# Zero rows no longer awaited by the first fetches, another order of loads, and new instruction orders on five engines

**Trace summary.** How to read it: one execution, slowest core, us unless ns; L and a number is a source line. 1 busy time by engine, 2 the same in 40 slices (tenths; PEclk the granted TensorE clock), 3 DMA queues, 4 the chain that set the end, 5 groups by cost and what they waited for, 6 DMA issues and landing times.

```text
span 396.9 us, 7038 instructions
## 1 busy us (share of the span) xinstructions
PE 305.2 (77%) x2012; PEld 264.2 (67%) x2012; DVE 218.5 (55%) x825; ACT 221.8 (56%) x521; POOL 138.6 (35%) x151
## 2 busy tenths in 40 slices
PE   8998407970260099998889699679889998889995
PEld 6766406550150099998889689679779886668885
DVE  4997203870020059674434447467347899768535
ACT  2765101620100067695444354568678999979993
POOL 2107770057777200005546556542616250000000
PEclk9999755996565579999999999899969999869999
DMA  7931110022122120001222236221215802033332
GB/s 235 345 155 47 54 50 13 1 68 74 55 68 67 48 54 2 0 2 41 78 78 69 75 86 217 76 64 42 68 32 164 246 9 81 26 87 79 86 98 81
DMA packets 28933, 31.97 MB, mean 81 GB/s; under 512 B 6736, under 2 KB 22226, under 8 KB 28768
## 3 DMA queue, kind: packets, MB, share of 16 engines
q1 hardware_dynamic: 24576, 23.06, 20.4%
q0 software_dynamic: 4320, 8.47, 6.5%
HBM read 19.95 MB, written 12.01 MB: 81 GB/s over the span
## 4 chain that ended last, share of the span: by engine, by line
PE 53%; another core or an unknown queue 15%; issue 11%; ACT 11%; DVE 7%; DMA 2%; SPq 0%; DVEq 0%; POOL 0%; ACTq 0%; POOLq 0%
PE PS L539 14%; PE PS L547 7%; PE PS L482 4%; PE PS L490 3%; PE PS L510 3%; PE PS L442 3%; PE PS L474 2%; PE PS L468 2%; PE PS L626 2%; ACT L1971 2%; PE PS L525 2%; PE PS L574 2%; PE PS L500 2%; ACT XT L1971 2%
## 5 line engine op out<-in xcount | busy, mean ns | idle before, releaser
L2377 POOL DMA_INDIRECT yc_scratch<-YS,XS x71 | 72.2, 1017 | 122.2 <-ACT YS L1907 103.4
L539 PE MATMUL PS<-XG,XT 128*128 128x128 f32 x568 | 73.5, 281 | 0.1
L539 PEld LDWEIGHTS PS<-XG,XT 128*128 128x128 f32 x568 | 69.4, 198 | 0.5 <-issue 0.2
L1284 DVE COPY XT<-WE 128x512 f32 x71 | 30.6, 435 | 58.3 <-PE PS L539 44.6
L547 PE MATMUL PS<-WE,HHE 128*128 x284 | 43.1, 287 | 13.7 <-DVE HHE L1272 12.5
L547 PEld LDWEIGHTS PS<-WE,HHE 128*128 128x128 f32 x284 | 37.6, 197 | 16.8 <-issue 16.4
L2370 POOL DMA_INDIRECT xs_scratch<-XA,POS x32 | 31.5, 986 | 45.4 <-DVE POS L1173 36.2
L482 PE MATMUL PS<-WB,EP 128*128 128x128 f32 x128 | 20.2, 324 | 31.3 <-DVE EP L1087 29.9
L482 PEld LDWEIGHTS PS<-WB,EP 128*128 128x128 f32 x128 | 19.2, 236 | 34.5 <-DVE EP L1087 32.7
L1900 ACT ACTIVATE EP<-PS 128x256 f32<-128x256 f32 x71 | 26.1, 385 | 28.1 <-PE PS L539 17.6
L2370 POOL DMA_INDIRECT xs_scratch<-XB,POS x32 | 31.2, 976 | 9.8 <-issue 9.8
(11 more groups left out here) (197 smaller groups left out, 649.2 us busy)
## 6 DMA issues: line engine op xcount, KB each, us to landing
XS<-xs_scratch SPq DMA_DIRECT2D x71, 65.0 KB
XB<-yc_scratch SPq DMA_DIRECT2D x8, 512.0 KB, 4.4
WE<-in_we SPq DMA_DIRECT2D x1, 3072.0 KB, 15.5
S<-in_w SPq DMA_DIRECT2D x10, 256.0 KB
X<-in_x SPq DMA_DIRECT2D x8, 256.0 KB, 5.4
out<-X SPq DMA_DIRECT2D x8, 256.0 KB, 2.2
XB<-in_w SPq DMA_DIRECT2D x6, 256.0 KB
yc_scratch<-YS,XS POOLq DMA_INDIRECT x71
```

The lines of the kernel that those rows point to most:

```text
L539: m = e.matmul(PS[k][:, f * 128:(f + 1) * 128], WC[:, u % 4, f * 128:(f + 1) * 128], XG[:, g % 2, j * 128:(j + 1) * 128], start=True, stop ...
L1284: e.tensor_copy(WC[:, u % 4, :], WE[:, bass.ds(reg[u // 4][u % 4], 512)]).then_inc(s_wc, 1)
L2377: e.indirect_dma_start(out=yc, out_offset=bass.IndirectOffsetOnAxis(ap=XS[:, g % 4, j, 128:129].bitcast(U32), axis=0), in_=YS[:, u % 8, :] ...
```

**Timings so far.**

| what | value |
|---|---|
| time, median of 3 runs | 397.16 us (394.47 to 398.62) |
| the profiled execution: its time, its span | 398.69 us, 396.9 us |
| TensorE matmul busy | 305.2 us (77%) |
| ScalarE busy | 221.8 us (56%) |
| VectorE busy | 218.5 us (55%) |
| GpSimd busy | 138.6 us (35%) |
| mean granted TensorE clock | 0.879 of full speed |

**Computes.**

```python
xn = layernorm(x)
f = xn @ W.T + b                                   # layer 0, attention
s = softmax(f @ f.T + 0.01 * clip(|i - j|, 0, 10)) @ f
scores, indices = top_k(sigmoid(xn @ router_w.T + routing_bias), 2)
shared = (silu(xn @ shared_gate.T) * (xn @ shared_up.T)) @ shared_down.T
g = silu(shared + sum of two experts' (silu(xn @ gate_w) * (xn @ up_w)) @ down_w, weighted)
x = x + s * g
xn = layernorm(x)                                  # layer 1
w = heads(xn @ Wqkv.T)
Pi = softmax over heads(sum(w_normed ** 2) * temp)
s = -(w * Pi) / (1 + sum(Pi_norm * w * w)) @ Wout.T + bout
sel = argmax(softmax(gelu(xn[last row] @ Wp1 + bp1) @ Wp2 + bp2))   # one expert for a sequence
g = silu(xn + 0.3 * ((gelu(xn @ W1[sel] + b1[sel]) @ W2[sel] + b2[sel]) @ Wo + bo))
x = x + s * g
```

**Change tried.** SyncE loads chunk 1 of x ahead of the weights WA and chunk 2 ahead of WB. The fetches wait for the zero rows from unit FULL (17) on and not from unit 0 on. The warming matmuls at the start are 32 and not 48. The results of chunks 3 to 6 are collected ahead of the loads of layer 1's chosen weights, and the first stores come later. On GpSimd, `scat(0)` stands ahead of the scatters of the last two tiles. The lists of TensorE, VectorE and ScalarE are in another order with other PSUM buffers; the same calls are made. The diff, cut to its core (of the TensorE list the first stage, of the ScalarE list the last):

```diff
-WARM = 48
+WARM = 32
...
             load_x(0)
             e.dma_start(C[:, 0:129], D["consts"][:, 0:129]).then_inc(d_id, 16)
+            load_x(1)
             e.dma_start(WA[:, :], D["wa"]).then_inc(d_wa, 16)
-            load_x(1)
+            load_x(2)
             e.dma_start(WB[:, :], D["wb"]).then_inc(d_wb, 16)
-            for c in range(2, 5):
+            for c in range(3, 5):
                 load_x(c)
...
                 if u == 0:
                     e.wait_ge(s_experts, 1)
-                    e.wait_ge(d_fill, 16 * (NE + 1))
                     e.wait_ge(d_disp[0], 16 * 2 * NTS[0])
                 if u == FULL:
+                    e.wait_ge(d_fill, 16 * (NE + 1))
                     e.wait_ge(d_disp[1], 16 * 2 * NTS[1])
...
+            collect(3)
+            collect(4)
+            collect(5)
+            collect(6)
             expert1(0)
...
             expert1(4)
-            collect(3)
-            collect(4)
-            collect(5)
-            collect(6)
             expert1(5)
             collect(7)
-            store(0)
-            store(1)
...
             expert1(14)
+            expert1(15)
+            store(0)
+            store(1)
             store(2)
             store(3)
-            expert1(15)
...
             disp(29)
+            scat(0)
             disp(30)
             disp(31)
-            scat(0)
             scat(1)
```

More of the change, by code:

```diff
@@ L301, in store, with ends @@
                             X[:, 4 * c:4 * c + 4, :].rearrange("p (b i) d -> p b (i d)", b=2)).then_inc(d_out, 16)
[L303 to L307, removed]
+            def ends():
+                e.wait_ge(s_ends, 1)
+                for i in range(NE):
+                    end = nc.values_load(CI[0:1, i:i + 1], engines=(mybir.EngineType.SP,), min_val=0, max_val=ROWS - 128,
+                                         skip_runtime_bounds_check_because="an expert's last row lies ahead of the next one's first")
+                    e.dma_start(xs[bass.ds(end, 128), :], ZB[:, :]).then_inc(d_fill, 16)
+            ends()
             fetch(0)
@@ L792, in _ @@
-            down_e(9, 3, s_xg, 4)
-            gate_up(11, 0)
+            features(0, 1)
+            features(1, 2)
+            gate(0, 3)
+            gate(1, 4)
+            turn_in(1, 5)
+            up(0, 6)
+            turn_in(2, 7)
+            up(1, 0)
+            features(2, 1, s_f, 1)
+            features(3, 3, s_sg, 1)
+            turn_f(0, 2)
+            down(0, 4, s_sg, 2)
+            turn_in(3, 5)
+            features(4, 7)
+            features(5, 6)
+            scores(0, 0)
@@ new lines, in _ @@
+            features(6, 1, s_f, 3)
+            features(7, 3, s_f, 4)
+            scores(1, 2)
+            turn_in(4, 4, s_sh, 1)
+            gate(2, 5)
+            features(8, 7, s_f, 5)
+            features(9, 6, s_f, 6)
+            up(2, 1, s_f, 7)
+            turn_f(1, 3, s_f, 8)
+            turn_f(2, 4)
+            gate(3, 5, s_sg, 3)
+            ranks(0, 3, s_ft, 2)
+            up(3, 4, s_ft, 3)
+            turn_f(3, 1, s_hh, 3)
+            gate(4, 5, s_sg, 4)
+            up(4, 1, s_ft, 4)
@@ new lines, in _ @@
+            gate(5, 5, s_sg, 5)
+            down(1, 3, s_places, 1)
+            turn_f(4, 4)
+            up(5, 1, s_hh, 5)
+            gate(6, 5, s_sg, 6)
+            up(6, 7)
+            down(2, 6)
+            turn_in(5, 3, s_sh, 2)
+            gate(7, 4, s_ft, 5)
+            turn_in(6, 1)
+            up(7, 5, s_sg, 7)
+            features(10, 6, s_sh, 3)
+            features(11, 7, s_hh, 7)
+            turn_in(7, 3)
+            features(12, 1)
+            gate(8, 6, s_f, 11)
+            up(8, 7, s_f, 12)
@@ new lines, in _ @@
+            down(3, 4, s_sg, 8)
+            features(13, 3, s_xt, 8)
+            features(14, 5)
+            gate(9, 1, s_f, 13)
+            features(15, 6, s_sg, 9)
+            up(9, 7, s_hh, 9)
+            gate(10, 4, s_sh, 4)
+            up(10, 3, s_f, 14)
+            down(4, 5, s_f, 15)
+            gate(11, 1, s_sg, 10)
+            up(11, 6, s_f, 16)
+            gate(12, 7)
+            up(12, 4, s_sg, 11)
+            gate(13, 3, s_hh, 11)
+            ranks(1, 5, s_sh, 5)
+            down(5, 1, s_sg, 12)
@@ new lines, in _ @@
+            up(13, 7, s_sg, 13)
+            turn_f(5, 6)
+            turn_f(6, 4, s_hh, 13)
+            gate(14, 3, s_sg, 14)
+            down(6, 1, s_sh, 6)
+            up(14, 5, s_places, 2)
+            gate(15, 7)
+            up(15, 6, s_ft, 6)
+            turn_f(7, 4, s_ft, 7)
+            unit_rows(3, s_sg, 15)
+            down(7, 1, s_sh, 7)
+            scores(2, 7, s_sg, 16)
+            scores(3, 5)
+            turn_p(0, 6)
+            turn_p(1, 4, s_ft, 8)
+            scores(4, 0, s_nm, 1)
@@ new lines, in _ @@
+            mix(0, 1, s_sh, 8)
+            turn_p(2, 2, s_nm, 2)
+            scores(5, 3, s_experts, 1)
+            turn_p(3, 7, s_nm, 3)
+            mix(1, 6)
+            scores(6, 5, s_nm, 4)
+            turn_p(4, 4)
+            scores(7, 0, s_nm, 5)
+            turn_p(5, 2, s_pt, 3)
+            mix(2, 3, s_nm, 6)
+            scores(8, 7, s_pt, 4)
+            mix(3, 1, s_s, 1)
+            mix(4, 5, s_nm, 7)
+            turn_p(6, 6, s_s, 2)
+            mix(5, 0, s_nm, 8)
+            turn_p(7, 4)
@@ new lines, in _ @@
+            mix(6, 3, s_s, 3)
+            turn_p(8, 7, s_nm, 9)
+            mix(7, 1, s_s, 4)
+            scores(9, 2)
+            scores(10, 5, s_s, 5)
+            mix(8, 6)
+            scores(11, 0, s_s, 6)
+            scores(12, 4)
+            turn_p(9, 3, s_s, 7)
+            turn_p(10, 7)
+            scores(13, 1, s_s, 8)
+            scores(14, 2, s_nm, 10)
+            turn_p(11, 5, s_nm, 11)
+            turn_p(12, 0, s_nm, 12)
+            mix(9, 6, s_s, 9)
+            scores(15, 4, s_nm, 13)
@@ new lines, in _ @@
+            turn_x(0, 3)
+            turn_p(13, 7, s_pt, 11)
+            mix(10, 1, s_nm, 14)
+            gate_up(0, 2, s_nm, 15)
+            mix(11, 5)
+            turn_x(1, 6, s_s, 10)
+            gate_up(1, 4, s_nm, 16)
+            gate_up(2, 3)
+            gate_up(3, 0, s_pt, 13)
+            down_e(0, 1, s_s, 11)
+            down_e(1, 7, s_pt, 14)
+            turn_x(2, 6, s_xg, 2)
+            down_e(2, 2)
+            down_e(3, 5, s_s, 12)
+            gate_up(4, 4)
+            gate_up(5, 3)
@@ L794, in _ @@
+            gate_up(6, 1, s_ys, 1)
+            down_e(4, 0)
+            gate_up(7, 7, s_ys, 2)
+            gate_up(8, 6)
+            down_e(5, 2, s_ys, 3)
+            down_e(6, 5, s_ys, 4)
+            turn_x(3, 4)
+            down_e(7, 3)
+            down_e(8, 0, s_ys, 5)
+            gate_up(9, 1)
+            gate_up(10, 7)
+            gate_up(11, 2, s_ys, 6)
+            down_e(9, 6)
             down_e(10, 5, s_ys, 7)
-            gate_up(12, 6)
-            gate_up(13, 4, s_ys, 8)
@@ L810, in _ @@
[L810 to L824, removed]
-            gate_up(25, 0, s_ys, 21)
@@ new lines, in _ @@
+            gate_up(14, 2)
+            gate_up(15, 5, s_ys, 11)
+            down_e(13, 3, s_ys, 12)
+            turn_x(4, 4)
+            down_e(14, 0, s_s, 13)
+            down_e(15, 1, s_pt, 15)
+            gate_up(16, 7, s_ys, 13)
+            gate_up(17, 6)
+            turn_x(5, 2)
+            gate_up(18, 3, s_ys, 14)
+            down_e(16, 5)
+            down_e(17, 4)
+            gate_up(19, 0, s_ys, 15)
+            down_e(18, 1, s_ys, 16)
+            gate_up(20, 7)
+            down_e(19, 6)
@@ new lines, in _ @@
+            gate_up(21, 2)
+            turn_x(6, 5, s_ys, 17)
+            down_e(20, 3)
+            gate_up(22, 4, s_ys, 18)
+            down_e(21, 1, s_ys, 19)
+            gate_up(23, 0)
+            down_e(22, 6, s_ys, 20)
+            gate_up(24, 7)
+            down_e(23, 2)
+            turn_x(7, 5)
+            gate_up(25, 3, s_ys, 21)
+            down_e(24, 1, s_ys, 22)
+            gate_up(26, 4)
+            down_e(25, 6, s_ys, 23)
+            gate_up(27, 0)
+            down_e(26, 2, s_ys, 24)
@@ new lines, in _ @@
+            gate_up(28, 7)
+            down_e(27, 5)
+            turn_x(8, 1, s_ys, 25)
+            gate_up(29, 3)
+            down_e(28, 6, s_ys, 26)
+            gate_up(30, 4)
+            down_e(29, 2, s_ys, 27)
+            gate_up(31, 0)
+            down_e(30, 5, s_ys, 28)
+            turn_x(9, 7)
+            gate_up(32, 1)
+            down_e(31, 6, s_ys, 29)
+            gate_up(33, 3)
+            gate_up(34, 2, s_ys, 30)
+            down_e(32, 4)
+            down_e(33, 5, s_ys, 31)
@@ new lines, in _ @@
+            turn_x(10, 0)
+            down_e(34, 7, s_xg, 10)
+            gate_up(35, 6, s_ys, 32)
+            gate_up(36, 1)
+            gate_up(37, 3)
+            down_e(35, 4, s_ys, 33)
+            gate_up(38, 2)
+            gate_up(39, 5, s_ys, 34)
+            down_e(36, 7, s_ys, 35)
+            gate_up(40, 0)
+            gate_up(41, 6)
```

(508 more changed lines are left out.)

1179 lines of the change are left out of this document (290 added, 889 removed).

**Estimate beforehand.** The prediction took GpSimd's scatter, during which the other engines stop, to bound the kernel where the change acts. It summed 397.2 - 5.1 (scatter stage) - 3 (layer 1) = 389 us, range 378 to 401.

**After the run.** The edit cost 1.2% of the run time.

The changed kernel takes 402.02 us (median of 10 runs, 398.69 to 404.82) where the kernel before takes 396.16 us on the same chip (10 runs, 394.47 to 400.25). The ratio is 1.0118, with a 95% interval of 1.0066 to 1.0171: slower by 1.2%. Some executions of every kernel are slow by some per cent whatever the code; medians here are over all runs and ratios over the fast ones alone, so that a ratio is not the quotient of two medians. The profiled execution has a span of 399.6 us against 396.9 us.

A forecast was written before the change was run, and what follows sets the result against it.

The forecast's parts named there:

- a net gain of 3 us: End of the kernel, layer 1: 6.4 us from fewer ScalarE function changes, less feed-forward work moved behind the last expert unit.
- The 5.1 us for scat(0) ahead of the last two tiles: Second scatter group: four of 40 writes wait until the first expert unit is done; stage and attention 5.1 us earlier.
- The table loads: ScalarE in layer 1: about five changes of function fewer at 1.28 us each, 6.4 us gained.
- The feed-forward moved behind the last unit: First sequences' feed-forward goes into a stage with ScalarE at 9 tenths; 3 us left of the 6.4 us gain.
- The wait for the zero rows, worth nothing: First fetch, issued at 110.23 us right behind the unit table at 109.43 us: moving the wait gains nothing.
- The start, taken as zero net: Kernel start: chunk 1 lands sooner, but TensorE does about 3 us more ahead of the first places; zero net.
- The strongest way to the other side: Second scatter group starts a 12 us stall later through a badly placed instruction fetch: 403 us; slower by over 1% got 0.18.
- The prediction's reading: During GpSimd's scatters: other engines stop for 10 us and more because their instructions are fetched behind the scattered rows.

**Why the prediction was wrong.**

**The main cause.** The kernel became slower because its new ScalarE list evicts the `ff_down` of sequence 10 behind five gates and three table loads, at 375.48 us, though TensorE had done its matmuls by about 366 us. That eviction frees the weights' buffer for sequence 15, so the load of sequence 15's weights starts at 376.40 us, and TensorE, which runs its list in order, stands 6.1 us ahead of `ff_up(15)` with `out1(2)` and all that follows behind it. The mean granted clock is 0.77 and 0.88 in the two stretches of 10 us from 370 us on, where it was 1.00 in the 10 us ahead of them. With that one eviction moved ahead of the gates the changed kernel took 395.64 to 397.07 us where the kernel before took 397.62 to 407.58 us on the same chip, a ratio of 0.985 (0.976 to 0.993); as it stands its ratio, on another chip, is 1.012 (1.007 to 1.017). With the eviction late and the scatter of the first result behind all tiles the kernel took 405.33 us on the chip where 396.45 us were measured with the early eviction, and TensorE stood 6.3 us at the same place. So this one eviction, with its wait and the lower clock behind it, turns a faster kernel into a slower one.

**The step that failed: what of the change lies on the path to the end.** The forecast read 5.1 us of gain from the scatter stage. For the end of the kernel it took a net gain of 3 us: 6.4 us for fewer table loads, less some feed-forward work moved there, as work that keeps ScalarE busy at 9 tenths and so shifts as a whole. Measured, the stretch behind the last expert result is 10.6 us longer (81.4 against 70.7 us), and 6.1 us of that are the wait. The new lists make a wait there that the kernel before does not have, and the sum has no term for one. It could have been read from the whole lists: an expert's weights have five buffers, `expert1(b)` waits for the eviction of `ff_down(b - 5)`, and the new lists put that eviction behind `gate1(0)` to `gate1(4)` while `ff_up(15)` stands ahead of `out1(2)` on TensorE. The forecast counted the functions of that list and did not follow what each call releases.

**The 5.1 us for scat(0) ahead of the last two tiles.** The prediction said that the scatters hold the other engines up, and that four writes fewer end the stage four writes earlier. That the stage ends earlier is borne out: between two runs on one chip whose lists up to 360 us differ in nothing but the place of that scatter, it ended 4.8 us earlier (137.93 against 142.77 us). The step that failed is that the rest starts that much earlier for good. The four writes run after the first expert result, where VectorE and ScalarE then stand for 8.9 and 8.4 us in all on no releaser that the trace names; the first result came 4.0 us sooner, the second 1.1 us later, the last at the same 319.12 us. In the kernel before, the same move alone gave a ratio of 1.0007 (0.9958 to 1.0056). The term is zero within some 2 us.

**The table loads.** Five changes of function fewer, 6.4 us, were counted behind the last unit. That was a miscount: the two lists have 19 and 16 of them there, and the traces show 19 and 16 table loads behind the last expert unit's Silu, three fewer or 3.8 us (45 and 41 in the whole kernel). Each takes 1.28 us. The Trainium skill (ScalarE: Activation LUTs, section "What ACT_TABLE_LOAD costs") gives about 1283 ns for the load, and the traces agree; it adds about 1380 ns of drain for a switch, which these rows do not show (a load of 1.28 us at 366.69 us follows an activation that ends at 366.67, and the next one starts at 367.98). ScalarE got no shorter path from the fewer loads: in the changed kernel it waits 7.1 us in one piece for TensorE.

**The feed-forward moved behind the last unit.** Taken as a loss of 3.4 us, which left 3 of the table loads' 6.4. The changed kernel is 7.9 us ahead at the last expert result, and with the eviction moved ahead it still needs 4.5 us more behind that result than the kernel before (75.3 against 70.7 us, on two chips). By traces from two chips the lead arises among the expert units: with the scatter of the first result behind all tiles the first result came at 181.06 us, as in the kernel before (181.45), but the last at 319.12 and not 326.16 us. That fits the lists, which do less of layer 1 among the expert units and more behind them, but no run tested that share by itself. With the eviction moved ahead the ratio of 0.985 would make 390 us of the 396.16 (an estimate), next to the forecast 389; that is luck, since no term of the sum stands for that lead.

**The wait for the zero rows, worth nothing.** It was off the path: the first fetch is issued right behind the unit table in both kernels (103.89 us behind 103.09 us after, 110.23 behind 109.43 before). The start, taken as zero net, cost little: the second scatter group starts 2.8 us later (84.68 against 81.88 us), and that does not tell which of the early changes it comes from.

**The strongest way to the other side** was given as an instruction fetch that falls badly and delays the second group by a stall of 12 us, for a time of 403 us. The time came near, by another road: the second group was 2.8 us late and the stage ended earlier than before.

**What to carry to other kernels.**

When lists of calls are reordered, write down for each buffer that is used in turn which call frees it and which load waits for that, and look for the freeing call in the new list. An eviction that frees a buffer for a load goes ahead of work that nobody waits for, even if it is short; here 0.45 us at the wrong place cost 6.1 us of TensorE.

Work that other engines stand for is not saved by putting it later in the same list; here four writes moved ended one stage 4.8 us earlier and gained nothing at the end. Ask what the engines do at its new place: if they are just as much in need of going on, it was moved only.

**What the runs showed of the hardware.**

While GpSimd's indirect writes ran, one every 1.28 us, the other engines stood for long with a releaser that the trace calls "remote": ScalarE 33.74 us in one piece in the changed kernel. The stand followed the writes when four of them were moved: 8.9 us of VectorE's and 8.4 us of ScalarE's waits came with them to 176 to 192 us. The prediction's reading, that the engines' own instructions are fetched behind the scattered rows, is shown by no run. The packets of the two instruction queues fit it in one place and not in the other: the changed kernel has none between 88 and 128 us, through most of ScalarE's 33.74 us, but in the run whose waits lie in 176 to 192 us none is moved between 172 and 192 us, though VectorE goes on twice in that time (at 184.37 and 190.18 us). So what the engines stood for stays open. The Trainium skill (Runtime: NRT & Kernel Launch, section "Instruction fetch mechanics") says that the sequencer refills a small instruction memory in blocks of 16 KiB through a DMA queue of its own, and that the cost of crossing a block is "mostly hidden". On the profile's page one instruction queue has 17 packets with 0.28 MB, 16 KB each, which agrees with the block; the other has 20 with 0.16 MB, 8 KB each, which does not. Whether these fetches are the waits no row names.

The one TensorE wait cost more than its length: behind 6.1 us of standing still the four matmuls of `ff_up` took 2.07 us and not 1.03 as without the wait, twice as long, as at the lower of the clock's two levels (1.2 and 2.4 GHz); the mean granted clock of that stretch is 0.77. In the run with a wait of 6.3 us at the same place they took 2.08 us.
